# A GNN stack on eight cores: all four compute engines get their instructions in another order

### What does this kernel compute?

```python
x = _layernorm(x + L0(x, adj))  # 8 heads of attention from a query and a key column, leaky ReLU, masked softmax,
                                # all heads projected to 128, + feats, sigmoid
x = _layernorm(x + L1(x, adj))  # (adj + (1+eps) I) x, then 128 -> 256 -> 128 with ReLU
x = _layernorm(x + L2(x, adj))  # (adj + eps I) x, 128 -> 512, RMS norm, SiLU, 512 -> 128
x = _layernorm(x + L3(x, adj))  # 4 heads of attention (width 32), leaky ReLU 0.2, masked softmax
# inside L0 and L3, for every head:
e    = leaky_relu(q[:, None] + k[None, :])
attn = softmax(where(adj > 0, e, -inf)) @ h
```

### What does the change do?

Only the lists in ORDER differ; each list holds the same steps as before, and no instruction is added or taken away. In VectorE's list kmax0 moves from behind bias_terms/1 to behind bias_terms/0, and qk3_weights moves to the front. In TensorE's list fold_qk3 moves ahead of rows0, values/0 of graph 0 ahead of the first spread, and fold_bias behind two spreads. In ScalarE's list value_weights/1 and values/1 move ahead of factors0, and values/0 ahead of the first edges. In GpSimd's list limits of graph 0 moves ahead of split0. The attention steps of the four graphs are then mixed in another way (3:edges0/1 and 3:weights0/1 come earlier, for one), and a few steps of the layers behind change places with their neighbours.

```diff
@@ -54,51 +54,51 @@
     tensor="""
-        0:fold_qk 0:rows0 0:fold_values/0 0:offsets0 0:fold_values/1 0:fold_qk3 0:turn_K0 0:values/1 0:fold_bias
-        0:spread0/0 0:values/3 0:spread0/1 0:values/0 0:spread0/2 1:values/3 1:values/1 0:values/2 0:attend/1
-        0:attend/0 0:spread0/3 1:spread0/1 0:attend/2 0:attend/3 2:values/0 1:spread0/3 1:spread0/0 1:values/0
-        0:attend/5 0:attend/4 1:spread0/2 2:values/1 1:values/2 2:values/2 2:spread0/1 2:spread0/3 1:attend/1
-        2:spread0/0 1:attend/0 1:attend/5 1:attend/3 1:attend/2 1:attend/4 0:aggregate1 2:values/3 3:values/3
...
-        0:turn_out3 3:rows3 2:turn_K3 2:spread3/1 3:offsets3 1:attend3 3:turn_K3 2:spread3/0 3:values3 1:turn_out3
-        3:spread3/1 3:spread3/0 2:attend3 2:turn_out3 3:attend3""",
+        0:fold_qk 0:fold_qk3 0:rows0 0:fold_values/0 0:offsets0 0:fold_values/1 0:turn_K0 0:values/1 0:values/0
+        0:spread0/0 0:spread0/1 0:fold_bias 0:spread0/2 1:values/1 0:values/3 0:values/2 0:attend/0 0:attend/1
+        1:spread0/2 0:spread0/3 1:values/2 1:spread0/0 0:attend/3 0:attend/2 0:attend/5 0:attend/4 1:values/0
+        1:spread0/1 2:values/0 1:values/3 2:spread0/0 2:values/2 1:spread0/3 2:values/1 2:spread0/1 1:attend/0
+        1:attend/1 1:attend/3 3:spread0/1 1:attend/2 2:values/3 1:attend/5 1:attend/4 3:values/3 0:aggregate1
...
+        2:values3 1:spread3/0 0:turn_out3 3:rows3 2:turn_K3 2:spread3/1 3:offsets3 1:attend3 3:turn_K3 2:spread3/0
+        1:turn_out3 3:spread3/0 2:attend3 3:values3 3:spread3/1 2:turn_out3 3:attend3""",
     scalar="""
-        0:value_weights/0 0:exponentials0 0:factors0 0:value_weights/1 0:values/1 0:edges0/0 0:edges0/1 0:values/0
-        0:values/3 0:edges0/2 1:values/1 1:values/3 0:values/2 0:edges0/3 1:edges0/1 2:values/0 1:edges0/0 1:edges0/3
-        1:values/0 1:edges0/2 0:tanh0 2:values/2 1:values/2 2:values/1 2:edges0/1 2:edges0/3 0:norm/T 2:edges0/0
...
-        0:out3_T 3:x3_T 2:exponentials3 2:values3 1:edges3/0 2:factors3 2:edges3/1 3:exponentials3 1:out3_T 2:edges3/0
+        0:value_weights/0 0:exponentials0 0:value_weights/1 0:values/1 0:factors0 0:values/0 0:edges0/0 0:edges0/1
+        0:edges0/2 0:values/3 1:values/1 0:values/2 0:edges0/3 1:edges0/2 1:values/2 1:edges0/0 1:values/0 1:edges0/1
+        0:tanh0 2:edges0/0 2:values/0 2:values/2 1:values/3 2:values/1 1:edges0/3 2:edges0/1 3:edges0/1 0:norm/T
...
         3:factors3 3:edges3/0 2:out3_T 3:values3 3:edges3/1""",
     vector="""
-        0:qk_weights 0:bias_terms/0 0:bias_terms/1 0:kmax0 0:bias_terms/2 0:logits0 0:bias_terms/3 0:qk3_weights
-        0:weights0/0 0:bias0 0:weights0/1 0:weights0/2 1:limits 0:head_sum/0 0:weights0/3 0:head_sum/1 1:weights0/1
-        0:head_sum/2 1:weights0/0 1:weights0/3 0:moments/T 1:weights0/2 1:head_sum/0 1:head_sum/1 1:head_sum/2
...
-        2:silu/0 1:norm/D 0:logits3 2:silu/1 1:kmax3 3:gate/0 3:gate/1 3:silu/0 2:residual2 1:logits3 3:silu/1
+        0:qk_weights 0:qk3_weights 0:bias_terms/0 0:kmax0 0:bias_terms/1 0:logits0 0:bias_terms/2 0:bias_terms/3
+        0:weights0/0 0:bias0 0:weights0/1 0:weights0/2 0:head_sum/0 0:weights0/3 1:limits 0:head_sum/1 0:head_sum/2
+        1:weights0/0 1:weights0/1 0:moments/T 1:weights0/2 2:weights0/0 1:weights0/3 1:head_sum/0 1:head_sum/1
+        1:head_sum/2 3:weights0/1 2:weights0/1 1:residual0 0:residual1 1:moments/T 0:moments/C 2:weights0/2 0:norm/C
+        2:weights0/3 2:head_sum/0 2:head_sum/1 3:weights0/2 3:weights0/0 2:head_sum/2 3:weights0/3 1:residual1
...
+        3:weights3/0 1:moments/F 2:normalise3 3:weights3/1 2:residual3 1:norm/F 2:moments/F 3:normalise3 3:residual3
         3:moments/F 2:norm/F 3:norm/F""",
     gpsimd="""
-        0:split0 0:own_terms 0:limits 0:x_terms 2:limits 1:x_terms 0:residual0 3:limits 0:rsqrt/T 0:bias_parts
...
+        0:limits 0:split0 0:own_terms 0:x_terms 2:limits 1:own_terms 1:x_terms 0:residual0 0:rsqrt/T 3:limits
+        0:bias_parts 2:x_terms 0:rsqrt/C 1:rsqrt/T 3:x_terms 0:rms 2:residual0 1:rsqrt/C 2:rsqrt/T 2:own_terms
```

More of the change, by code:

```diff
@@ L62 @@
[L62 to L66, removed]
@@ L67 @@
-        1:project2 3:aggregate2 0:values3 0:rows3 3:hidden2/1 3:hidden2/0 0:offsets3 1:turn_x3 2:turn_silu/0 0:turn_K3
-        1:rows3 2:turn_silu/1 2:project2 0:spread3/1 1:offsets3 3:turn_silu/0 0:spread3/0 3:turn_silu/1 3:project2
-        2:turn_x3 1:spread3/1 1:turn_K3 1:values3 2:rows3 0:attend3 2:offsets3 3:turn_x3 2:values3 1:spread3/0
-        0:turn_out3 3:rows3 2:turn_K3 2:spread3/1 3:offsets3 1:attend3 3:turn_K3 2:spread3/0 3:values3 1:turn_out3
-        3:spread3/1 3:spread3/0 2:attend3 2:turn_out3 3:attend3""",
@@ L72 @@
-    scalar="""
-        0:value_weights/0 0:exponentials0 0:factors0 0:value_weights/1 0:values/1 0:edges0/0 0:edges0/1 0:values/0
-        0:values/3 0:edges0/2 1:values/1 1:values/3 0:values/2 0:edges0/3 1:edges0/1 2:values/0 1:edges0/0 1:edges0/3
-        1:values/0 1:edges0/2 0:tanh0 2:values/2 1:values/2 2:values/1 2:edges0/1 2:edges0/3 0:norm/T 2:edges0/0
[L76 to L81, removed]
-        0:out3_T 3:x3_T 2:exponentials3 2:values3 1:edges3/0 2:factors3 2:edges3/1 3:exponentials3 1:out3_T 2:edges3/0
+        0:fold_qk 0:fold_qk3 0:rows0 0:fold_values/0 0:offsets0 0:fold_values/1 0:turn_K0 0:values/1 0:values/0
@@ new lines @@
+        0:spread0/0 0:spread0/1 0:fold_bias 0:spread0/2 1:values/1 0:values/3 0:values/2 0:attend/0 0:attend/1
+        1:spread0/2 0:spread0/3 1:values/2 1:spread0/0 0:attend/3 0:attend/2 0:attend/5 0:attend/4 1:values/0
+        1:spread0/1 2:values/0 1:values/3 2:spread0/0 2:values/2 1:spread0/3 2:values/1 2:spread0/1 1:attend/0
+        1:attend/1 1:attend/3 3:spread0/1 1:attend/2 2:values/3 1:attend/5 1:attend/4 3:values/3 0:aggregate1
+        3:values/1 0:hidden1 2:spread0/2 3:values/2 0:project1 2:spread0/3 3:spread0/3 3:spread0/2 2:attend/0
@@ new lines @@
+        2:attend/1 2:attend/2 3:spread0/0 0:aggregate2 2:attend/3 2:attend/5 2:attend/4 1:aggregate1 3:values/0
+        1:hidden1 0:hidden2/1 0:hidden2/0 1:project1 3:attend/1 3:attend/0 3:attend/3 3:attend/2 1:aggregate2
+        3:attend/5 3:attend/4 2:aggregate1 1:hidden2/0 2:hidden1 1:hidden2/1 0:turn_silu/1 2:project1 0:turn_silu/0
+        3:aggregate1 0:project2 3:hidden1 1:turn_silu/1 1:turn_silu/0 2:aggregate2 3:project1 2:hidden2/1 2:hidden2/0
+        1:project2 0:turn_x3 3:aggregate2 0:rows3 0:values3 3:hidden2/1 1:turn_x3 3:hidden2/0 0:offsets3 1:rows3
@@ new lines @@
+        2:turn_silu/0 2:turn_silu/1 1:offsets3 0:turn_K3 2:project2 0:spread3/1 3:turn_silu/0 3:turn_silu/1
+        0:spread3/0 1:values3 3:project2 1:turn_K3 1:spread3/1 2:turn_x3 2:rows3 0:attend3 2:offsets3 3:turn_x3
+        2:values3 1:spread3/0 0:turn_out3 3:rows3 2:turn_K3 2:spread3/1 3:offsets3 1:attend3 3:turn_K3 2:spread3/0
+        1:turn_out3 3:spread3/0 2:attend3 3:values3 3:spread3/1 2:turn_out3 3:attend3""",
+    scalar="""
+        0:value_weights/0 0:exponentials0 0:value_weights/1 0:values/1 0:factors0 0:values/0 0:edges0/0 0:edges0/1
+        0:edges0/2 0:values/3 1:values/1 0:values/2 0:edges0/3 1:edges0/2 1:values/2 1:edges0/0 1:values/0 1:edges0/1
+        0:tanh0 2:edges0/0 2:values/0 2:values/2 1:values/3 2:values/1 1:edges0/3 2:edges0/1 3:edges0/1 0:norm/T
+        0:sum1 2:values/3 1:tanh0 3:values/3 0:relu1 3:values/1 2:edges0/2 3:values/2 2:edges0/3 3:edges0/3 3:edges0/2
+        1:norm/T 0:sum2 3:edges0/0 1:sum1 3:values/0 1:relu1 0:squares/1 2:tanh0 0:squares/0 0:tanh2/1 2:norm/T 1:sum2
+        2:sum1 0:tanh2/0 3:tanh0 1:squares/0 2:relu1 1:squares/1 0:silu_T/0 0:silu_T/1 3:sum1 1:tanh2/1 1:tanh2/0
+        3:relu1 1:silu_T/1 2:sum2 1:silu_T/0 2:squares/0 2:squares/1 0:x3_T 3:sum2 2:tanh2/0 2:tanh2/1 0:values3
+        3:squares/1 1:x3_T 3:squares/0 0:exponentials3 2:silu_T/0 2:silu_T/1 0:factors3 1:exponentials3 3:tanh2/0
+        3:tanh2/1 0:edges3/1 3:silu_T/0 3:silu_T/1 0:edges3/0 2:x3_T 1:factors3 1:edges3/1 3:norm/D 1:values3 0:out3_T
+        3:x3_T 2:exponentials3 1:edges3/0 2:values3 2:factors3 2:edges3/1 3:exponentials3 1:out3_T 2:edges3/0
@@ L83 @@
         3:factors3 3:edges3/0 2:out3_T 3:values3 3:edges3/1""",
     vector="""
-        0:qk_weights 0:bias_terms/0 0:bias_terms/1 0:kmax0 0:bias_terms/2 0:logits0 0:bias_terms/3 0:qk3_weights
-        0:weights0/0 0:bias0 0:weights0/1 0:weights0/2 1:limits 0:head_sum/0 0:weights0/3 0:head_sum/1 1:weights0/1
-        0:head_sum/2 1:weights0/0 1:weights0/3 0:moments/T 1:weights0/2 1:head_sum/0 1:head_sum/1 1:head_sum/2
-        2:weights0/1 2:weights0/0 1:residual0 0:residual1 1:moments/T 2:weights0/2 0:moments/C 2:weights0/3
@@ new lines @@
+        0:weights0/0 0:bias0 0:weights0/1 0:weights0/2 0:head_sum/0 0:weights0/3 1:limits 0:head_sum/1 0:head_sum/2
+        1:weights0/0 1:weights0/1 0:moments/T 1:weights0/2 2:weights0/0 1:weights0/3 1:head_sum/0 1:head_sum/1
+        1:head_sum/2 3:weights0/1 2:weights0/1 1:residual0 0:residual1 1:moments/T 0:moments/C 2:weights0/2 0:norm/C
```

(15 more changed lines are left out.)

### What did one profiled run look like?

The page is one execution under the profiler, slowest core; times in us unless marked ns, Lnnn a source line. Parts: engine busy times, 40 slices in busy tenths (PEclk is TensorE's granted clock), DMA queues, the critical chain, the costliest instruction groups (busy, mean ns, idle before and its releaser), DMA issues.

```text
span 130.7 us, 2623 instructions; the slowest of 8 cores (127.8 to 130.7 us)
## 1 busy us (share of the span) xinstructions
PE 118.5 (91%) x793; PEld 92.2 (71%) x798; DVE 106.7 (82%) x365; ACT 87.0 (67%) x207; POOL 49.4 (38%) x88
## 2 busy tenths in 40 slices
PE   6997899999999999999999999999997799987900
PEld 2385754988599779986799779778586556656900
DVE  6602809999988999999999949758889996999881
ACT  4000399999999679996604574853899799899000
POOL 2000084130079605830397455134353225263340
PEclk9999999999999999999999999999999999999755
DMA  4899992000000000000000000000000000001012
GB/s 112 213 253 199 281 333 85 0 0 3 0 5 0 0 0 0 8 0 0 0 8 0 0 0 0 0 5 0 3 3 0 0 5 0 0 0 45 0 40 80
DMA packets 4573, 5.48 MB, mean 42 GB/s; under 512 B 336, under 2 KB 3920, under 8 KB 4560
## 3 DMA queue, kind: packets, MB, share of 16 engines
q1 hardware_dynamic: 4560, 5.32, 14.9%
HBM read 4.79 MB, written 0.52 MB: 41 GB/s over the span
## 4 chain that ended last, share of the span: by engine, by line
PE 58%; DVE 20%; DMA 7%; issue 5%; ACT 4%; SPq 2%; POOL 1%; POOLq 1%; DVEq 0%; ACTq 0%
PE bank L576 16%; DVE Wt L999 8%; PE bank L563 7%; DMA fpw_sb<-fpw 7%; PE bank L622 5%; DVE zsum L1021 5%; PE bank L588 4%; PE bank L684 3%; PE bank L668 3%; PE bank L545 3%; PE bank L640 3%; ACT Wt L777 2%; PE bank L613 2%; PE bank L630 2%; PE bank L523 2%
## 5 line engine op out<-in xcount | busy, mean ns | idle before, releaser
L777 ACT ACTIVATE Wt<-bank,minus_E,E 128x256 f32<-128x256 f32 x96 | 46.2, 617 | 0.3
L999 DVE SCALAR_TENSOR_TENSOR Wt<-Wt,E,limit 128x256 f32<-128x256 f32 x96 | 41.1, 493 | 3.2 <-POOL limit L1126 3.0
L576 PEld LDWEIGHTS bank<-G,Wt 128*128 128x128 f32 x256 | 29.8, 192 | 1.4 <-issue 1.3
L576 PE MATMUL bank<-G,Wt 128*128 128x129 f32 x256 | 30.4, 275 | 0.0
L1021 DVE SCALAR_TENSOR_TENSOR zsum<-bank,rden,zsum 128x128 f32<-128x128 f32 x56 | 15.5, 343 | 0.3
L563 PE MATMUL bank<-Wp,xT 128*128 128x512 f32 x32 | 15.5, 595 | 0.0
L1193 POOL TENSOR_TENSOR row_R<-row_R 64x256 f32<-64x256 f32 x4 | 3.0, 738 | 20.8 <-ACT row_R L749 20.8
L545 PE MATMUL bank<-row_R,select 96*128 96x256 bf16 (+1 forms) x48 | 8.8, 276 | 0.7 <-POOL row_R L1196 0.4
L733 ACT COPY G<-bank 128x512 f32<-128x512 f32 x16 | 8.8, 636 | 0.1
L622 PE MATMUL bank<-late_sb,agg2T 128*128 128x512 f32 x16 | 8.2, 592 | 0.1
L721 ACT COPY Wp<-bank 128x512 f32<-128x512 f32 x2 | 1.2, 576 | 10.5 <-PE bank L487 10.5
(11 more groups left out here) (149 smaller groups left out, 232.1 us busy)
## 6 DMA issues: line engine op xcount, KB each, us to landing
adjT<-adjT SPq DMA_DIRECT2D x4, 256.0 KB, 10.2
late_sb<-late SPq DMA_DIRECT2D x1, 833.0 KB, 12.1
rows_sb<-row_pack SPq DMA_DIRECT2D x1, 704.0 KB, 10.9
xT<-xT SPq DMA_DIRECT2D x4, 128.0 KB, 5.1
fpw_sb<-fpw SPq DMA_DIRECT2D x1, 512.0 KB, 9.1
x_in<-x SPq DMA_DIRECT2D x4, 128.0 KB, 9.9
out<-x SPq DMA_DIRECT2D x4, 128.0 KB, 1.8
fold_sb<-fold SPq DMA_DIRECT2D x1, 320.0 KB, 3.6
```

The lines of the kernel that those rows point to most:

```text
L576: mm = pe.matmul(out_bank[:, k:k + GV], Wt[p][:, m, h, n * P:(n + 1) * P], G[p][:, m, h, :], start=m == 0, stop=m == NB - 1)
L777: nc.scalar.activation(weight_buffer[s][p][:, m, h, :], bank(g, f"spread{s}", c)[:, k * N:(k + 1) * N], ACT.Relu, scale=E[s][p][:, m, colu ...
L999: nc.vector.scalar_tensor_tensor(out=w, in0=w, scalar=E2[s][p][:, m, column:column + 1], in1=limit[g][:, m, :], op0=ALU.add, op1=ALU.min). ...
```

### How fast was the old version?

| | |
|---|---|
| time, median of 3 (lowest to highest) | 133.55 us (131.95 to 134.08) |
| profiled execution: its own time, span of the slowest core | 132.83 us, 130.7 us |
| spans of the 8 cores | 127.8 to 130.7 us |
| busy: TensorE, VectorE, ScalarE, GpSimd | 118.5, 106.7, 87.0, 49.4 us |
| chain that ended last, by engine | TensorE 58%, VectorE 20%, DMA 7%, issue 5%, ScalarE 4% |
| layer 0's edges on ScalarE and caps on VectorE (both layers of attention) | 96 at 617 ns mean, 96 at 493 ns mean |
| copy of a 128x512 bank by ScalarE | 636 ns mean |

### Did it help?

Run time went up by 0.81%.

The changed kernel takes 133.81 us (median of 21 runs, 133.09 to 142.98) where the kernel before takes 132.75 us (median of 21 runs in the same rounds). The ratio is 1.0081, with a 95% interval of 1.0053 to 1.011: slower by 0.8%, small but clear of noise, and on the other side of the 132.9 us that were forecast.

What follows compares the result with a forecast made beforehand. The prediction took a serial chain to bound the opening and full engines the rest. From 133.55 us it subtracted 0.45 for the opening and 0.2 for gaps in the middle, giving 132.9 us, range 131.3 to 134.6.

Steps and rivals of the forecast that it cites:

- A reordering adds no work: Whole kernel: the new order can only fill the small gaps left or lengthen them.
- the same work at the same density: Between 20 and 62 us: the engines were expected to do unchanged work, as densely packed as before.
- the full engines leave no slack: After the opening: ScalarE and TensorE 10.00 us of 10 busy (20 to 30 us), VectorE 9.90, so only small gaps remain.
- The opening: Serial start of the kernel: maximum 0.65 us earlier, about 0.45 through at the offsets, ScalarE keeping 0.2 to 0.5.
- limits made first: GpSimd's list in the opening: limits made before the split let VectorE follow the first edge at once; no size given.
- the bias sums hold the maximum: Opening, VectorE: the keys' maximum follows two bias steps; with one ahead it starts at 13.16 us instead of 13.81.
- 0.2 us for gaps filled in the middle: Middle of the kernel: small gaps filled by the new order, a gain of 0.2 us, given as an estimate.
- nothing for the layers behind: Later layers: neighbours change places at stages filled by TensorE, so no gain or loss was counted.
- The strongest way to the other side: ScalarE's list: graph 3's early edges stall it 1 to 3 us, kernel 136.5 us; slower by over 2% had 0.09.

### Why was the prediction wrong?

The main cause of the 0.8% is a collision between GpSimd and VectorE that the new order brings about. GpSimd's two bias subtractions (33x768 and 1x768, 1.62 and 1.52 us) now run while VectorE caps edge weights (Wt<-Wt,E,limit, 128x256) and no longer while it adds up heads (zsum<-bank,rden,zsum, 128x128). Each holds one cap for 1.68 us in place of 0.48, 2.4 us together, on all eight cores. With one wait that puts the subtractions back beside the head sums, and all else as changed, the kernel took 130.31 us against 132.69 for the changed kernel on the same chip. With the subtractions cut to two of their 768 columns it took 130.28 us. So the rest of the new order is a gain (a ratio of 0.9849 to the kernel before), and the collision turns it into a loss (1.0081).

The number forecast, 132.9 us, looks closer than it is. It started from 133.55 us, the median of three runs of the kernel before, which over 21 runs takes 132.75. So it meant 0.5% faster, and the kernel is 0.8% slower; that 133.81 us still lies in the range of 131.3 to 134.6 is no sign of a right mechanism.

The traces show where the time went. Each row has the lowest and the highest of the eight cores, in us; 'changed' is its profiled execution beside the one with the wait:

| stretch | before | changed | changed, with the wait |
|---|---|---|---|
| first cap to the end of the last cap of layer 0 | 46.3 to 46.4 | 48.0 to 48.1 | 45.6 (one core 46.2) |
| from there to the first cap of layer 3 | 33.8 | 34.1 | 34.2 |
| first cap of layer 3 to the end | 30.3 to 31.7 | 30.1 to 30.3 | 30.1 |

Layer 0 is the stretch with the collision, and the 2.4 us of the two caps are the whole difference between the last two columns there.

The runs show that caps are held and head sums are not. For the reason, the Trainium skill says on "SBUF — State Buffer", section "Who interferes with whom": VectorE's second SBUF port pair is shared with GpSimd under an exclusive lock, an instruction of VectorE with two SBUF inputs contends for it with a GpSimd instruction that reads SBUF, and whichever starts first blocks the other, while an instruction of VectorE with at most one SBUF input, outside the two-port modes, does not contend. The trace agrees with that rule: caps read Wt and limit, both in SBUF, began 0.22 and 0.13 us behind a subtraction and went to 1.68 us; head sums read the bank in PSUM and zsum, and took 1.64 us for six beside the subtractions. No run here moved an operand alone, so the port as the reason rests on that page.

Point by point:

- "A reordering adds no work, so it can only fill the small gaps that are left or lengthen them", and "the same work at the same density" between 20 and 62 us: this step failed. It put nothing for longer instructions, and an instruction's duration depended on what GpSimd did beside it. The same 365 instructions of VectorE took 110.1 us in place of 106.7, and the twelve caps ahead of graph 1's head sums took 7.59 us on core 5, where with the subtractions put back beside the head sums twelve take 5.17.
- That the full engines leave no slack was right, and is why the collision counted in full. From 36 to 48 us VectorE was busy for 11.89 of 12 us with or without it; TensorE was busy for 10.58 us with it and 12.00 without. The 2.4 us on two caps came back as 2.38 us of kernel.
- The opening, forecast as 0.65 us at the maximum of the keys, 0.45 left at the offsets behind it and a first edge that may come no sooner: right in the main on the cores shown (core 5, before core 2, counted from the first bias sum). The maximum came 0.55 us sooner (1.07 to 0.52), the offsets 0.54 (1.64 to 1.10), the logits only 0.22 (2.25 to 2.03), the first edge 0.06 later (5.43 to 5.49). What was lost at the logits is again a collision: the pair of bias sums that now stands ahead of them took 1.02 us and not 0.62, beside GpSimd's limits, which had moved up to just there (12.49, 0.62 us). It cost nothing in the end: in the run with the wait, on a core where the logits came 1.83 us behind the first bias sum, the first edges still came at 5.48.
- That limits made first would let VectorE follow the first edge at once was right: in the kernel before the first cap had a wait of 3.04 us that limits ended, and now it came 0.57 us sooner (6.74 to 6.17). With the maximum alone moved, in the kernel before, the first cap came only 0.10 us sooner, and the ratio was 0.9962 (0.9911 to 1.0012).
- That the bias sums hold the maximum was taken from one core. What was missed is that they are not the gate on every core: on five of the eight profiled cores of the changed kernel, and on three before, the maximum waits for the keys on TensorE. In the repeat of the changed kernel it starts 1.46 us (11.62 - 10.16) behind the first bias sum on core 0:

```profile
10.16 0.48 DVE L927 TENSOR_SCALAR bias_terms<-fpw_sb,fold_sb 128x128 f32<-128x128 f32 x2
...
11.62 0.43 DVE L946 TENSOR_REDUCE kmax<-bank 32x1 f32<-32x256 f32 x1 [0.98 <-PE bank L516]
```

- 0.2 us for gaps filled in the middle, and nothing for the layers behind: the first about right, the second not. Without the collision the new order ends at a ratio of 0.9849 (0.978 to 0.9918), about 1.6 us by the medians (131.91 to 130.31). By the table, 0.3 us of that lie between the first caps of layers 0 and 3 (0.7 gained in layer 0, 0.4 lost behind it). The opening gives up to 0.6 us, on cores where the bias sum is the gate. The rest lies in layer 3, where three cores of the kernel before took 31.1 to 31.7 us and every core took 30.1 with the wait. Which reordered steps do that was not tried.
- The strongest way to the other side, ScalarE held by the early edges of graph 3: this did not happen. Those edges ran in one block with their neighbours (12 in 5.68 us, no idle). ScalarE's later wait of 3.80 us was the wake of the late caps; with the collision gone it was 1.50 us.
- TensorE's clock: in all but one of the first 21 runs cores 4 to 7 had a mean of 0.95 to 0.98, cores 0 to 3 one of 0.97 to 0.98, and the spans of cores 4 to 7 were the longest. In the profiled execution cores 4 and 5, with the drop, took 113.8 and 113.9 us from the first cap to the end, cores 0 to 3 took 112.3 to 112.5. So it adds to the time of those runs, but isn't needed for the ratio, which was 1.0081 both times. The 1.1 us between the two medians (133.81, and 132.69 in the repeat without the drop) are not all its own: the kernel before took 132.75 us in the first rounds and 131.91 beside the repeat. What brought the drop on, and why the ratio stayed the same, stays open.

The trace of the kernel before had the warning in it, in a row outside those that the prediction rests on: one cap at twice its length, beside another instruction of GpSimd that reads SBUF (timeline of VectorE, of GpSimd, kernel before):

```profile
22.20 0.95 DVE L999 SCALAR_TENSOR_TENSOR Wt<-Wt,E,limit 128x256 f32<-128x256 f32 x1
...
21.98 0.89 POOL L1150 TENSOR_TENSOR x_bias<-x_in,bias 128x256 f32<-128x256 f32 x1
```

The mean of a group (493 ns) hides this; the longest of the group (947 ns) shows it.

### What carries over to other kernels?

Before steps are reordered, look up for each GpSimd step which VectorE instructions will run beside it: here the steps whose VectorE partner read two tensors in SBUF were a cost (a cap went from 0.48 to 1.68 us), and those whose partner read one of them from PSUM were free (six head sums in 1.64 us). Compare the longest and the median of a group of instructions, not its mean, and ask who ran beside the longest. Where VectorE is the full engine, letting GpSimd wait idle (2.00 us here) can be worth more (2.38 us) than keeping it busy, and moving such a step elsewhere helps only if nothing of the same kind is met there: moved to the opening, the subtractions and the steps pushed back by them stretched three of the first four caps, and the kernel took 132.32 us where it takes 130.28 with the subtractions cut.

### What did the runs show of the hardware that was not expected?

- A GpSimd subtraction on one single partition (1x768) held a VectorE instruction on 128 partitions for as long as one on 33 partitions did: 1.68 us each, 1.20 over the median. What counted was when the GpSimd instruction ended: a held cap ended 0.27 to 0.29 us behind it, with the subtractions beside the caps (40.47 against 40.19, 42.08 against 41.79), with one of them moved beside a cap of the old order (44.99 against 44.72) and with x_bias in the kernel before (23.15 against 22.87). GpSimd itself lost little: 1.62 and 1.52 us against 1.46 beside head sums.
- Back to back, the two subtractions left a gap of 0.08 us (40.19 to 40.27), and still exactly one cap got through per subtraction.
- The clock drop on cores 4 to 7 came in the first rounds of the changed kernel (mean granted clock 0.89 to 0.91 on these cores between 20 and 30 us) and not in its repeat (both dies 0.98).
